# Attention values projected before the retrieval, and the second norm's statistics moved up on VectorE

### Which function is being tuned?

```python
queries = x @ q_w
keys = x @ k_w
values = x @ v_w
scores = jnp.einsum('btc,bsc->bts', queries, keys)
...
scores = scores * weights[None, :, :]
retrieved = jnp.einsum('bts,bsc->btc', scores, values)
return retrieved @ o_w.T * out_scale.astype(dtype)
...
h = _L0_tok_ref(x)
h = h + _L0_attn_ref(_layernorm(h, axis=-1), ...)
h = h + _L0_ffn_ref(_layernorm(h, axis=-1), ...)
```

### Which lines change?

TensorE before forms the retrieval from the normed tokens (`xn`), transposed, in bank `P_QR`; ScalarE copies it to `ret_t`; TensorE multiplies it by `wvo` into bank `P_O` (`project`); VectorE adds that to the residual. After, TensorE multiplies the transposed normed tokens by `wvo` one stage earlier (`values`, in bank `P_QR`), ScalarE copies the result to `xn_v`, and the retrieval, with its operands swapped, lands in `P_O` in the layout of the residual, so that VectorE adds it directly. The chunk states are formed from `xn_v` in place of `xn`. `project` and `save_ret` are gone; `xn` has one buffer instead of two. On TensorE `values` and the second half of `tokens` stand among the transposes, ahead of the gate. On ScalarE the second `save_h` moves ahead of `gates`. On VectorE the sum that reads the places out of `P_O` comes first in the step, the residual additions, the second norm's statistics and variance come ahead of the gate's scores, and `norm2` moves from the end of the step to after `choose`. GpSimd sends two rows' transfers, where it sent nine, ahead of the second norm's power. Some small tiles share memory. The diff, cut:

```diff
--- before.py
+++ after.py
@@ -122,14 +122,14 @@
 
         resid = sb("resid", [C, B, TILES * C])
         x_in = [sb(f"x_in{u}", [C, CHUNKS]) for u in range(2)]
-        xn = [sb(f"xn{u}", [L, TILES, C]) for u in range(2)]
+        xn = sb("xn", [C, TILES, C])
+        xn_v = [sb(f"xn_v{u}", [L, TILES, C]) for u in range(2)]
         xn_dec = [sb(f"xn_dec{u}", [L, TILES, C]) for u in range(2)]
         xn_t = [sb(f"xn_t{u}", [C, PTOK]) for u in range(2)]
         q_t = [sb(f"q_t{u}", [C, PTOK]) for u in range(2)]
         q_dec = [sb(f"q_dec{u}", [C, PTOK]) for u in range(2)]
         prob = [sb(f"prob{u}", [L, PTOK]) for u in range(2)]
         state = [sb(f"state{u}", [C, TILES, C]) for u in range(2)]
-        ret_t = sb("ret_t", [C, PTOK])
...
@@ -460,7 +460,7 @@
                     pool.wait_ge(ids_ready, b + 1)
                     pool.wait_ge(share_ready, b + 1)
                     pool.sem_inc(passed_pool, 1)
-                    send_rows(*s5, range(9))
+                    send_rows(*s5, range(2))
                 if s3:
                     b = s3[0]
 
@@ -469,7 +469,7 @@
                         pool.wait_ge(xn2_ready, b)
                     nc.gpsimd.tensor_tensor(rstd2, ve2, half_neg[:], ALU.pow).then_inc(rstd2_ready, 1)
                 if s5:
-                    send_rows(*s5, range(9, 11))
+                    send_rows(*s5, range(2, 11))
                 if s1:
                     b = s1[0]
 
@@ -536,12 +536,12 @@
                         act.wait_ge(s_psum, 2 * b - 2)
                     nc.scalar.copy(xn_t[v][:, hf * HTOK:(hf + 1) * HTOK], P_S[:, 0:HTOK]).then_inc(xn_t_ready, 1)
 
-                def save_ret(b, o):
+                def save_values(b, v, used, o):
                     hf = HALVES[o]
-                    act.wait_ge(r_psum, 2 * b + o + 1)
-                    if positive(2 * b):
-                        act.wait_ge(o_psum, 2 * b)
-                    nc.scalar.copy(ret_t[:, hf * HTOK:(hf + 1) * HTOK], P_QR[:, 0:HTOK]).then_inc(ret_ready, 1)
+                    act.wait_ge(v_psum, 2 * b + o + 1)
+                    if positive(2 * b - 2):
+                        act.wait_ge(r_psum, 2 * b - 2)
+                    nc.scalar.copy(xn_v[v][:, hf * HT:(hf + 1) * HT, :].rearrange("p t c -> p (t c)"), P_QR[0:L, :]).then_inc(v_ready, 1)
 
                 def save_q(b, v, used, o):
                     hf = HALVES[o]
@@ -584,11 +584,12 @@
                 def norm1(b, v, used):
                     act.wait_ge(shift1_ready, b + 1)
 
-                    if positive(2 * b - 2):
-                        act.wait_ge(r_psum, 2 * b - 2)
+                    if positive(2 * b):
+                        act.wait_ge(xn_t_psum, 2 * b)
+                        act.wait_ge(xn_dec_ready, b)
                     act.sem_inc(passed_act, 1)
                     for t in range(TILES):
-                        last = nc.scalar.activation(xn[v][:, t, :], resid[0:L, b, t * C:(t + 1) * C], ACT.Identity,
+                        last = nc.scalar.activation(xn[0:L, t, :], resid[0:L, b, t * C:(t + 1) * C], ACT.Identity,
                                                     scale=rstd1[:, t:t + 1], bias=shift1[:, t:t + 1])
                     last.then_inc(xn_ready, 1)
 
@@ -597,7 +598,7 @@
                     act.wait_ge(xn_ready, b + 1)
                     if positive(2 * b - 2):
                         act.wait_ge(g_psum, 2 * b - 2)
-                    nc.scalar.activation(xn_dec[v][:], xn[v][:], ACT.Copy, scale=mask[:, 0:1]).then_inc(xn_dec_ready, 1)
+                    nc.scalar.activation(xn_dec[v][:], xn[0:L], ACT.Copy, scale=mask[:, 0:1]).then_inc(xn_dec_ready, 1)
 
                 def sigmoids(b):
 
@@ -606,20 +607,23 @@
                         act.wait_ge(share_ready, b)
                     nc.scalar.activation(top_sig[:], top_val[:], ACT.Sigmoid).then_inc(share_sig, 1)
 
-                if s3:
-                    save_ret(s3[0], 0)
                 if s2:
                     save_xn_t(*s2, 0)
                 if s1:
                     save_h(s1[0], 0)
-                if s3:
-                    save_ret(s3[0], 1)
                 if s4:
                     save_xn2_t(*s4, 0)
                 if s2:
                     save_xn_t(*s2, 1)
+                if s2:
+                    save_values(*s2, 0)
                 if s4:
                     save_xn2_t(*s4, 1)
+                if s1:
+                    save_h(s1[0], 1)
+                if s2:
+                    save_values(*s2, 1)
+                if s4:
                     gates(s4[0], 0)
                 if s2:
                     save_q(*s2, 0)
...
@@ -629,8 +633,6 @@
                     sigmoids(s4[0])
                 if s4:
                     gates(s4[0], 1)
-                if s1:
-                    save_h(s1[0], 1)
                 if s2:
                     save_q(*s2, 1)
                 if s4:
@@ -788,11 +790,14 @@
                                                            scalar=decay_len[:, 0:1], in1=part,
                                                            op0=ALU.mult, op1=ALU.add).then_inc(state_step, 1)
 
-                def send_places(b, z, used):
+                def read_places(b):
 
                     dve.wait_ge(place_psum, b + 1)
                     nc.vector.tensor_tensor(place[:], P_O[0:L, 0:TILES * E].rearrange("p (j e) -> p j e", e=E),
                                             region_s.unsqueeze(1).to_broadcast([L, TILES, E]), ALU.add).then_inc(place_read, 1)
+
+                def send_places(b, z, used):
+
                     nc.vector.tensor_reduce(assigned_sum[:], assigned[:].rearrange("p j e -> p e j"), AX.X, ALU.add).then_inc(place_step, 1)
                     dve.wait_ge(place_step, 4 * b + 1)
                     dve.wait_ge(place_read, b + 1)
...
@@ -920,37 +925,38 @@
                                                        mv2[:, t, 0:1], rstd2[:, t:t + 1], ALU.subtract, ALU.mult)
                     last.then_inc(xn2_ready, 1)
 
+                if s5 and not last_batch(s5[0]):
+                    read_places(s5[0])
                 if s5:
                     add_half(s5[0], 1, P_H, y_psum, y_added)
                 if s3:
                     states(s3[0], s3[1], 1)
                     decay_queries(s3[0], s3[1], 1)
+                    add_half(s3[0], 0, P_O, r_psum, h2_ready)
                 if s4:
                     low_half(*s4)
                 if s5 and not last_batch(s5[0]):
                     send_places(*s5)
+                if s3:
+                    add_half(s3[0], 1, P_O, r_psum, h2_ready)
+                    stats2_of(s3[0])
+                    means2(s3[0])
+                    variance2(s3[0])
                 if s4:
                     read_scores(s4[0])
-                if s3:
-                    add_half(s3[0], 0, P_O, o_psum, h2_ready)
-                if s4:
                     best_scores(s4[0])
                     hidden(s4[0], 0)
                     choose(s4[0])
                 if s3:
-                    add_half(s3[0], 1, P_O, o_psum, h2_ready)
-                    stats2_of(s3[0])
+                    norm2(*s3)
                 if s4:
                     hidden(s4[0], 1)
-                if s3:
-                    means2(s3[0])
                 if s4 and last_batch(s4[0]):
                     first_rows(*s4)
+                    read_places(s4[0])
                     send_places(*s4)
                 if s2:
                     decay_queries(s2[0], s2[1], 0)
-                if s3:
-                    variance2(s3[0])
                 if s1:
                     means1(s1[0])
                 if s2:
@@ -970,8 +976,6 @@
                     first_rows(*s4)
                 if s1:
                     shift_of(s1[0])
-                if s3:
-                    norm2(*s3)
                 if isinstance(it, int) and 1 <= it < SPLITS:
                     if it == 1:
...
@@ -1133,48 +1137,48 @@
                     pe.wait_ge(state_step, 7 * b + (7 if o else 4))
                     pe.wait_ge(q_dec_ready, 2 * b + o + 1)
 
-                    if o == 0:
-                        pe.wait_ge(q_ready, 2 * b + 2)
-                    if positive(2 * b + o):
-                        pe.wait_ge(ret_ready, 2 * b + o)
-                    for j in range(HT):
-                        c = HT * HALVES[o] + j
-                        tok = slice(c * L, (c + 1) * L)
-                        dst = P_QR[:, j * L:(j + 1) * L]
-                        last = nc.tensor.matmul(dst, xn[w][:, c, :], prob[w][:, tok], start=True, stop=(c == TILES - 1))
-                        if c < TILES - 1:
-                            last = nc.tensor.matmul(dst, state[w][:, c, :], q_dec[w][:, tok], start=False, stop=True)
-                    last.then_inc(r_psum, 1)
-
-                def queries(b, v, used, o):
-                    pe.wait_ge(xn_t_ready, 2 * b + o + 1)
-                    if positive(2 * b + o):
```

(74 more changed lines are left out.)

### What did one profiled run look like?

How to read it: one execution, slowest core, us unless ns; L and a number is a source line. 1 busy time by engine, 2 the same in 40 slices (tenths; PEclk the granted TensorE clock), 3 DMA queues, 4 the chain that set the end, 5 groups by cost and what they waited for, 6 DMA issues and landing times.

```text
span 905.3 us, 22641 instructions
## 1 busy us (share of the span) xinstructions
PE 768.6 (85%) x6614; PEld 660.8 (73%) x6615; DVE 596.8 (66%) x2355; ACT 441.9 (49%) x711; POOL 566.1 (63%) x554
## 2 busy tenths in 40 slices
PE   4689999999999989999886608999999989999880
PEld 4577787777877777877764407999988978888770
DVE  5366778877798768977767553555545546666663
ACT  1455676656665557556644303544444434444430
POOL 2111466766667666866657773777777767776761
PEclk9799999999999999999998758999999989999995
DMA  7000112222122111411111133333333378988886
GB/s 270 23 23 23 46 34 57 62 58 61 28 59 59 55 37 49 106 34 39 34 34 38 48 93 90 99 106 106 106 103 106 106 181 208 229 230 219 226 195 148
DMA packets 104377, 86.55 MB, mean 96 GB/s; under 512 B 12790, under 2 KB 94116, under 8 KB 104055
## 3 DMA queue, kind: packets, MB, share of 16 engines
q1 hardware_dynamic: 81328, 47.53, 21.6%
q0 software_dynamic: 16192, 31.30, 11.6%
q10 hardware_dynamic: 6791, 6.98, 2.4%
HBM read 44.78 MB, written 42.32 MB: 96 GB/s over the span
## 4 chain that ended last, share of the span: by engine, by line
PE 24%; DMA 8%; issue 7%; POOL 5%; DVE 3%; SPq 2%; ACT 1%; POOLq 0%; DVEq 0%; ACTq 0%
PE bank L1353 7%; PE bank L1088 4%; PE bank L1089 4%; PE bank L1090 4%; DMA results<-state,x_in 4%; POOL results L491 3%; PE bank L1331 2%; POOL routed L451 2%; DMA x_in<-routed 2%; DMA ret_t<-routed 2%; SPq L400 1%; PE bank L1237 1%; DMA state<-results 1%; SPq L389 1%; SPq L398 0%
## 5 line engine op out<-in xcount | busy, mean ns | idle before, releaser
L451 POOL DMA_INDIRECT routed<-rows,dst x256 | 261.0, 1020 | 139.3 <-issue 137.5
L491 POOL DMA_INDIRECT results<-state,x_in x190 | 188.6, 992 | 78.1 <-issue 52.1
L662 ACT COPY q_t<-bank 128x512 f16<-128x512 f16 x125 | 73.1, 585 | 197.9 <-PE bank L1331 192.5
L1088 PE MATMUL bank<-q_t,w_h 128*128 128x256 f16 x500 | 138.0, 276 | 0.0
L1089 PE MATMUL bank<-q_t,w_h 128*128 128x256 f16 x500 | 137.6, 275 | 0.0
L1090 PE MATMUL bank<-q_t,w_l 128*128 128x256 f16 x500 | 137.6, 275 | 0.0
L1046 DVE TENSOR_TENSOR q_dec<-q_t,bank 128x512 f32<-128x512 f32 x63 | 43.2, 686 | 65.2 <-ACT q_t L669 49.3
L1046 DVE TENSOR_TENSOR xn_t<-q_dec,bank 128x512 f32<-128x512 f32 x62 | 42.5, 686 | 62.9 <-ACT q_dec L669 60.8
L1331 PE MATMUL bank<-ident_h,x_in 128*128 128x128 f16 x380 | 38.1, 224 | 39.0 <-DMA x_in<-routed 38.9
L1057 DVE TENSOR_SCALAR state<-bank,x_in 128x128 f32<-128x128 f32 x190 | 57.9, 346 | 20.1 <-PE bank L1353 11.2
L491 POOL DMA_INDIRECT results<-state,ret_t x60 | 58.3, 972 | 20.0 <-issue 16.8
(11 more groups left out here) (159 smaller groups left out, 1907.3 us busy)
## 6 DMA issues: line engine op xcount, KB each, us to landing
x_in<-routed SPq DMA_DIRECT2D x95, 132.0 KB
x_in<-x_t SPq DMA_DIRECT2D x16, 480.5 KB, 3.6
xn<-results SPq DMA_DIRECT2D x15, 420.0 KB
xn_dec<-results SPq DMA_DIRECT2D x14, 420.0 KB
out<-resid SPq DMA_DIRECT2D x10, 420.0 KB
routed<-rows,dst POOLq DMA_INDIRECT x256
ret_t<-routed SPq DMA_DIRECT2D x30, 132.0 KB
results<-state,x_in POOLq DMA_INDIRECT x190
```

What stands on the lines that cost most here:

```text
L451: nc.gpsimd.indirect_dma_start(routed, bass.IndirectOffsetOnAxis(dst[v][:, n:n + 1], 0), rows[v][:, k, j, :], None, bounds_check=ROWS - 1, ...
L491: nc.gpsimd.indirect_dma_start(results, bass.IndirectOffsetOnAxis(xg[v][:, j, C:C + 1].bitcast(I32), 0), y_s[v % YS][:, j, :], None, bound ...
L662: nc.scalar.copy(xg_t[v % 2], P_T[v % 2][:].bitcast(F16)[:, 0:2 * R].rearrange("p (h r) -> p h r", h=2)).then_inc(xg_t_ready, 1)
L1088: nc.tensor.matmul(to, w_high, x[:, 0, :], start=True, stop=False)
```

### What were the times without the change?

| | before |
|---|---|
| median of 3 runs | 907.3 us (902.4 to 908.9) |
| profiled execution | 907.19 us, span 905.3 us |
| granted TensorE clock, mean over the span | 0.942 |
| TensorE matmul (PE) busy | 768.6 us, 85% |
| TensorE weight load (PEld) busy | 660.8 us, 73% |
| VectorE (DVE) busy | 596.8 us, 66% |
| ScalarE (ACT) busy | 441.9 us, 49% |
| GpSimd (POOL) busy | 566.1 us, 63% |
| stretch 255 to 286 us: PE, DVE, ACT, POOL busy | 29.33, 25.45, 19.48, 21.88 of 31 us |

### What was expected?

The prediction took nearly full TensorE to bound the first part's pipeline, so only idle time could be gained: about 10 plus 5 us in 11 steps, 3 us in filling and draining, second part unchanged; 907 - 18 = 889 us, range 876 to 904.

### Faster or slower?

New time over old: 1.0041, so close to no change.

The kernel after takes 907.6 us, the median of 20 runs (904.6 to 911.2), against 904.2 us before: ratio 1.0041, interval 1.0026 to 1.0055. That is no gain, and 3.4 us lost. The forecast was 889 us. The two profiled executions lie the other way round, at 907.2 us before and 904.8 us after, so times of this kernel are compared by their medians and the traces are read for single steps.

What follows compares the result with a forecast made beforehand.

Steps and rivals of the forecast that it cites:

- The idle of transposes and gate: First part's pipeline, TensorE: of 11.6 us waiting for ScalarE to empty one bank, about 10 us would go.
- VectorE's reorder: First part's pipeline: statistics fill VectorE's gap before the gate's scores, normalization leaves the step's end; about 5 of 9 us return.
- The strongest way to a slower end: Step's start: retrieval waits twice for VectorE; 3 us late in 16 steps loses 48, about 937 us; slower by over 1%: 0.08.
- the second part's time: Kernel's second part, after the pipeline: claimed to keep its time.
- filling and draining the pipeline: Five or so steps in effect: last batches' chain loses copy and projection, values precede queries; estimated 3 us net gain.

### Why was the prediction wrong?

The forecast was 889 us, 18 us faster; the kernel after took 907.6 us, 0.41% slower than the 904.2 us of before.

**Main cause.** A step of the pipeline is one chain: TensorE from the first retrieval to the gate, VectorE from the gate's scores to the fourth hidden product, TensorE's last contraction. The change moved work out of the chain and about as much into it. On VectorE 3.6 us of additions and statistics left the stretch behind the gate, and 2.1 us of normalization, which had stood behind the fourth product, came in. On TensorE the second half of tokens and the values came in ahead of the gate, which ends 11.8 us after the first retrieval where it ended at 10.6. So a step takes 27.7 us instead of 27.8 to 28.0. With tokens put back behind the first expansion (and their copy behind the first gates on ScalarE), the gate ended at 10.7 us, a step took 26.7 us, and the kernel took 893.8 us, 13.8 us less. That run shows the work put ahead of the gate to be what spent most of the gain. Its 13.8 us hold more than the earlier gate, as TensorE's wait ahead of the expansions and most falls of the clock went with it.

**What made it slower.** The chain alone would leave a small gain. Two things took more than that. VectorE runs the middle steps as a loop of two steps a turn, and at each turn the retrieval now waits for VectorE's sum of the places: the first four steps with a turn took 125.3 us together where they took 119.4. And TensorE's clock fell more often, behind TensorE's new waits: five times between 120 and 430 us of the profile, where it fell twice before, and the median granted clock of the runs went from 0.949 to 0.941. With the normalization right behind the second hidden product, four of these falls were gone, and the kernel took 899.6 us, 8 us less. The two losses overlap at the turns.

**The idle of transposes and gate.** In eleven steps (120 to 430 us of the profile) TensorE's transposes and gate had waited 11.6 us, nearly all of it for ScalarE. The prediction counted about 10 of these as gone, and they went to zero. The step that failed is the next one, which booked this idle as time of the kernel. TensorE passed the transposes without a pause, ended the gate 1.2 us later, and waited longer further on: the expansions' idle rose from 5.2 to 20.8 us over eleven steps. Idle time ahead of one instruction was no slack of the step, since VectorE's list, which begins with the gate's scores, set when the step could end.

**VectorE's reorder.** The prediction said that filling VectorE's gap ahead of the gate's scores with statistics, and taking the normalization from the step's end, would return about 5 of 9 us of TensorE's waits for VectorE. This term failed too. The gap did shrink, from 3.96 to 1.71 us, and the tokens' wait of 3.9 us went. But the prediction asked only where the normalization left, not where it arrived: ahead of the second hidden product, which started at 311.01 us, right behind the normalization begun at 308.95 us, while TensorE waited 1.90 us for it. The Trainium skill, "PSUM — Partial Sum Buffer", section "Engine vs sequencer instructions", says that VectorE's queue is strictly first in, first out; the trace agrees (308.95, then 311.01 us, in the written order). With the normalization right behind that product, the wait moved ahead of the attention scores (13.7 us in eleven steps), a step inside a turn still took 27.7 us, and the kernel took 899.6 us, mostly by falls of the clock that were gone. With the normalization behind the fourth product, VectorE's stretch was 2.0 us shorter, but VectorE's end of the step then held up the next retrieval (25.7 us of waits in eleven steps), and the kernel took 906.1 us.

**The strongest way to a slower end.** The prediction named the bank that retrieval and places now share: a retrieval late by 3 us in each of 16 steps would make it 937 us. The wait came, but only where VectorE's loop turns: 6.3 us in eleven steps. With the places read at the end of the step before, the kernel took 903.9 us, 3.7 us less.

**Parts outside the pipeline.** The prediction kept the second part's time; places of the last batch are made at 506.5 us in both profiles, and from 500 us on the profiles have 405 and 403 us. The three microseconds counted as gained in filling and draining the pipeline do not show: the first batch's places come 0.5 us earlier (89.7 against 90.2 us).

**What stays open.** Of the 8 us that came with the normalization behind the second product, the traces show some 6 behind falls of the clock that were gone; where the rest came from is not shown. How the 13.8 us that came with the tokens put back divide between the earlier gate, the filled wait and the clock was not separated, and no run combined the edits.

### What carries over to other kernels?

Idle time summed over an engine's groups is not a saving: follow one step through the engines, and count only what shortens the chain that closes on itself. For every operation that is moved, ask both where it leaves and which stretch it enters, on the chain or beside it. Work that is put into a gap ahead of the instruction on which another engine's list depends delays that whole list as soon as it is longer than the gap.

### What did the runs show of the hardware?

In the kernel after, VectorE stood idle for 2.2 to 2.9 us at each of four turns of its loop, in which it waited for nothing the profile shows ("issue"). Before, it was 0.2 to 1.4 us. Work queued ahead of the turn seems to hide most of it; no run moved that work alone. Before, the eight normalizations stood last and the next instruction came after 0.43 us of such idle in one turn; after, a single short operation stood last and the idle in the same turn was 2.44 us. From the short operation (L910, L915) to the turn's first instruction it is about the same in both, 2.6 us:

```profile
262.75 2.13 DVE L919 TENSOR_SCALAR xn<-resid,mv,rstd 120x128 f32 x8
...
265.31 0.69 DVE L758 TENSOR_TENSOR resid<-bank,resid 120x512 f32 x1 [0.43 <-issue]
```

```profile
262.16 0.16 DVE L915 SCALAR_TENSOR_TENSOR shift<-mv,rstd 120x8 f32<-120x8 f32 x1
...
264.76 0.22 DVE L796 TENSOR_TENSOR place<-bank,route_s 120x64 f32<-120x64 f32 x1 [2.44 <-issue]
```

The retrieval then waited 1.0 to 2.7 us for the places at each turn, and the first four steps with a turn summed to 125.3 us where they had summed to 119.4 before; with the places read at the end of the step before, they summed to 117.7 us (28.8, 30.5, 29.6, 28.8). The Trainium skill, "Runtime: NRT & Kernel Launch", section "Instruction fetch mechanics", says that a taken branch to a target outside the instructions held makes the sequencer fetch them first. The trace agrees as far as the idle lies at each turn and is put down to issue, and one packet of an instruction queue moves inside each of the four gaps, as in that from 320.43 to 323.32 us. For which engine that packet is, it does not show.

TensorE's clock fell after some of the new waits. Behind one of 2.13 us the two query matmuls took 1.81 us instead of 0.97, at a granted clock of 0.95 over that step; of its two levels, 1.2 and 2.4 GHz, that is a short stay at the lower one. With waits of 1.4 us at most, in the run with the normalization behind the second product, the same step kept 1.00. In these traces the length of a single wait does not tell whether the clock falls: in the kernel after a wait of 2.10 us at 284 us was followed by matmuls at full speed, and in the kernel before the clock fell at 217 us behind single waits of 0.76 and 0.31 us.
